# Block attention: three banks for maxima, four shared ones for scores, and ScalarE as the only reader of the results' bank

**Trace summary.** How to read it: one execution, slowest core, us unless ns; L and a number is a source line. 1 busy time by engine, 2 the same in 40 slices (tenths; PEclk the granted TensorE clock), 3 DMA queues, 4 the chain that set the end, 5 groups by cost and what they waited for, 6 DMA issues and landing times. The chain is left out here.

```text
span 1953.7 us, 35776 instructions
## 1 busy us (share of the span) xinstructions
PE 1691.5 (87%) x12958; PEld 1383.7 (71%) x12958; DVE 1205.7 (62%) x2677; ACT 895.1 (46%) x1805; POOL 619.3 (32%) x571
## 2 busy tenths in 40 slices
PE   5879999999999568879999769889994499999991
PEld 4666666666666447858888635569993499999991
DVE  4566776676667666655555358766665556566543
ACT  2305656666666444443333256544441144444433
POOL 1340000000003645567777424433330212333111
PEclk9889999999999779999999979999997599999996
DMA  5795422443240481024444263001114113333214
GB/s 189 267 168 78 78 52 47 63 78 62 47 62 27 146 273 44 34 62 72 71 74 68 41 151 87 1 1 44 44 44 173 35 34 121 94 95 85 79 15 172
DMA packets 143785, 164.91 MB, mean 84 GB/s; under 512 B 70794, under 2 KB 115968, under 8 KB 143616
## 3 DMA queue, kind: packets, MB, share of 16 engines
q1 hardware_dynamic: 107968, 111.60, 21.5%
q0 software_dynamic: 28544, 47.35, 11.3%
q10 hardware_dynamic: 7104, 3.67, 1.2%
HBM read 104.75 MB, written 61.08 MB: 85 GB/s over the span
## 5 line engine op out<-in xcount | busy, mean ns | idle before, releaser
L772 DVE TENSOR_REDUCE att_neg_max<-att_m_ps 128x1 f32<-128x320 f32 x496 | 230.3, 486 | 123.6 <-PE att_m_ps L519 115.8
L1897 PE MATMUL silu_h_ps<-silu_xT,silu_w_part 128*128 128x320 f32 x1536 | 236.8, 313 | 0.9 <-DVE silu_xT L1993 0.9
L1897 PEld LDWEIGHTS silu_h_ps<-silu_xT,silu_w_part 128*128 128x128 f32 x1536 | 227.3, 189 | 2.1 <-DVE silu_xT L1993 1.3
L519 PE MATMUL att_m_ps<-att_k,att_q 96*128 96x384 f32 x496 | 199.7, 411 | 11.8 <-DMA att_q<-qk 4.2
L905 POOL DMA_DIRECT2D att_q<-att_max_row x40 | 20.2, 505 | 435.8 <-DVE att_max_row L780 435.7
L519 PEld LDWEIGHTS att_m_ps<-att_k,att_q 96*128 96x128 f32 x496 | 94.2, 190 | 72.8 <-DVE att_neg_max L772 29.5
L1862 POOL DMA_INDIRECT summed<-silu_y,all_table x40 | 64.1, 1603 | 256.8 <-DVE silu_y L2033 153.8
L1623 POOL DMA_INDIRECT part<-layer_xT,all_table x72 | 119.3, 1658 | 59.4 <-DVE layer_xT L1744 44.7
L1909 PE MATMUL silu_y_ps<-silu_w_part,silu_h_part 128*128 128x256 f32 x960 | 117.9, 285 | 2.2 <-DVE silu_w_part L2009 2.2
L1909 PEld LDWEIGHTS silu_y_ps<-silu_w_part,silu_h_part 128*128 128x128 f32 x960 | 117.3, 194 | 2.5 <-DVE silu_w_part L2009 2.5
L715 ACT ACTIVATE att_prob_g<-att_g_ps 128x512 f32<-128x512 f32 (+1 forms) x128 | 74.6, 582 | 88.4 <-PE att_g_ps L561 85.3
(11 more groups left out here) (315 smaller groups left out, 4021.6 us busy)
## 6 DMA issues: line engine op xcount, KB each, us to landing
experts_w<-in_dram SPq DMA_DIRECT2D x24, 1024.0 KB, 8.4
qk<-qkv_part POOLq DMA_DIRECT2D x32, 512.0 KB, 3.5
att_k<-qk SPq DMA_DIRECT2D x192, 64.0 KB, 2.3
att_q<-qk SPq DMA_DIRECT2D x168, 64.0 KB, 3.9
v<-qkv_v POOLq DMA_DIRECT2D x8, 544.0 KB, 4.9
att_v<-v SPq DMA_DIRECT2D x8, 544.0 KB, 5.3
qkv_x<-in_dram SPq DMA_DIRECT2D x8, 512.0 KB, 5.6
rows<-att_context SPq DMA_DIRECT2D x8, 512.0 KB, 5.3
```

Of the source, the lines that this page charges most:

```text
L519: nc.tensor.matmul(bank[:, 0:2 * LOCAL].rearrange("p (a n) -> p a n", a=2), q[b][0:MROW, x, :], local_and_global(b, x), start=True, stop=T ...
L772: ins = nc.vector.tensor_reduce(neg_max[b][:, x - 1:x], bank[:, 0:LOCAL + 2 * BLK], AX.X, ALU.max, negate=True)
L1897: mm = nc.tensor.matmul(h_ps[u % 2][a][:, :], w12_part[f % RING][wp][:, a, k, :], xT[s][xp][:, k, rows], start=(i == 0), stop=(i == 3 * KD ...
```

**Timings so far.**

| what | value |
|---|---|
| median of three runs | 1957.84 us (1955.69 to 1966.75) |
| profiled execution, its own time and its span | 1955.44 us, 1953.7 us |
| busy over the span: PE, DVE, ACT, POOL | 87%, 62%, 46%, 32% |
| busy between 500 and 560 us (attention): PE, DVE, ACT | 58.64, 41.62, 37.92 us of 60 |
| one maximum on DVE, 320 and 512 wide (L772, L774) | 486 ns, 685 ns |
| one exponential on ACT of global and of local scores (L715, L719) | 582 ns, 584 ns |
| the two half-height exponentials (L722, L723) | 0.38 us each |
| one exponential of a full step (L707) | 1023 ns |
| copy of turned results to the context (L375), on ACT and on DVE | 217 ns, 218 ns (medians) |
| granted TensorE clock between 200 and 620 us | 1.00 of full speed |

**Reference program.**

```python
scale = 1 / sqrt(16)                       # q, k, v: heads of hidden @ W.T + b, in 64 blocks of 64
first_ctx = attend(q[0],  all keys, all values)      # full rows, likewise the last block
second_ctx = attend(q[1], keys of blocks 0, 1, 2, 63)        # likewise the last but one
inner = q[l] @ keys of blocks l-1, l, l+1            # l = 2 .. 61
first_band, last_band = q[l] @ k[0], q[l] @ k[63]
aw = softmax(concat([first_band, inner, last_band]) * scale)
mid_ctx = aw @ values of the same blocks
x = layernorm(hidden + ctx)
```

**Modification.** The banks are dealt anew: three for maxima instead of two, and one group of four for all scores. A full step takes half of the four in turn; a band step takes bank 0 or 1 in turn for the global scores and always banks 2 and 3 for the local ones. Each product waits for the reader of the bank it is about to write. All copies out of the results' bank, raw and turned, are made by ScalarE; before, VectorE made the raw ones and every other turned one. After the last pair the normalisations that GpSimd made go to VectorE and ScalarE, in a new order.

```diff
-        m_ps = [m.ps(f"m_ps{i}", [P, 512]) for i in range(2)]
-        g_ps = m.ps("g_ps", [P, 4, P])
-        b_ps = [m.ps(f"b_ps{i}", [P, 2, 4, P]) for i in range(2)]
+        m_ps = [m.ps(f"m_ps{i}", [P, 512]) for i in range(3)]
+        s_ps = m.ps("s_ps", [P, 4, 4, P])
...
+        def banks_of(i):
+            if i >= DB:
+                return None, slice(2 * (i % 2), 2 * (i % 2) + 2)
+            return i % 2, slice(2, 4)
+
+        def written(i):
+            own, two = banks_of(i)
+            return ([] if own is None else [own]) + list(range(4))[two]
...
-        NORM_BY = {"dve": (1, 4, 7, 10), "pool": (2, 5, 8, 11, 14), "act": (0, 3, 6, 9, 12, 13, 15, 16)}
+        NORM_BY = {"dve": (1, 3, 5, 7, 9, 11, 13), "act": (0, 2, 4, 6, 8, 10, 12, 14, 15, 16)}
...
-                bank = m_ps[u % 2]
+                bank = m_ps[u % 3]
...
-                if u >= 2:
-                    pe.wait_ge(m_reduced, u - 1)
+                if u >= 3:
+                    pe.wait_ge(m_reduced, u - 2)
...
+            readers = {}
+
+            def bank_read(bank):
+                if bank in readers:
+                    pe.wait_ge(*readers[bank])
...
             def scores(g, third):
...
                 l0, nb = 1 + 4 * i, blocks_of(i)
+                bank_read(order[third])
...
-                    if g > 0:
-                        pe.wait_ge(g_exp, e * DB + i)
-                    nc.tensor.matmul(g_ps[:, 0:nb, :], kg[b][0:ROWS, :], q[b][0:ROWS, l0:l0 + nb, :],
+                    nc.tensor.matmul(s_ps[:, own, 0:nb, :], kg[b][0:ROWS, :], q[b][0:ROWS, l0:l0 + nb, :],
                                      start=True, stop=True).then_inc(g_done, 1)
+                    readers[own] = g_exp, e * DB + i + 1
                 elif third == 1:
-                    if g >= 2:
-                        pe.wait_ge(exp_done, g - 1)
...
                     mm.then_inc(s_done, 1)
+                    for bank in order[1:]:
+                        readers[bank] = exp_done, g + 1
...
         @block.scalar
...
+            def keep(w):
+                e, n = divmod(w, OUTS)
+                tiles = slice(ENDS, ENDS + 2) if n == DB else tiles_of(n)
+                act.wait_ge(out_turned, w + 1)
+                turned = o_ps[:, (1 + w % 2) * P:(2 + w % 2) * P].rearrange("p (n a d) -> p n a d", n=2, a=2)
+                nc.scalar.copy(context[:, tiles, e:H:PAIRS, :], turned[:, 0:tiles.stop - tiles.start, :, 0:VW]).then_inc(kept, 1)
+
+            def out(g):
+                w = finished(g)
+                if w is None:
+                    return
+                act.wait_ge(pv_done, g + 1)
+                if results(g - 1) > 0:
+                    act.wait_ge(out_turned, results(g - 1))
+                nc.scalar.copy(raw[w % 2][:, :], o_ps[:, 0:P]).then_inc(o_out, 1)
...
             for g in range(TOTAL):
                 x = g % 2
+                out(g - 2)
+                if finished(g - 3) is not None:
+                    act.wait_ge(pv_done, g - 1)
+                    keep(finished(g - 3))
                 if g % STEPS >= DB:
-                    keep_even(g)
                     act.wait_ge(s_done, g + 1)
...
         @block.vector
...
-                for at in units[:1]:
-                    maximum(*ms, at)
-                out(g - 2)
-                w = finished(g - 3)
-                if w is not None and w % 2 == 1:
-                    dve.wait_ge(pv_done, g - 1)
-                    keep(dve, nc.vector.tensor_copy, w)
-                for at in units[1:]:
+                for at in units:
                     maximum(*ms, at)
...
         @block.gpsimd
...
             join(DB)
-            for n in NORM_BY["pool"][1:]:
-                normalise(n)
```

More of the change, by code:

```diff
@@ L291, in attend @@
         s_done, exp_done, pv_done, o_out = m.sem("s_done"), m.sem("exp_done"), m.sem("pv_done"), m.sem("o_out")
-        out_turned, kept_by = m.sem("out_turned"), [m.sem(f"kept_by_{a}") for a in ("act", "dve")]
+        out_turned, kept = m.sem("out_turned"), m.sem("kept")
         hidden_in = [m.sem(f"hidden_in{i}") for i in range(2)]
@@ L297, in attend @@
             "eps_set", "parted", "aggregated", "std_done", "inv_done", "shift_done"))
-        normed = {by: m.sem(f"normed_by_{by}") for by in ("dve", "pool", "act")}
+        normed = {by: m.sem(f"normed_by_{by}") for by in ("dve", "act")}
         row_turned, row_copied, stored = m.sem("row_turned"), [m.sem(f"row_copied{i}") for i in range(2)], m.sem("stored")
@@ L367, in products @@
                     inv_sum[n % INVERSES][:, j, :].rearrange("p (h a) -> p h a", a=1).broadcast_to([P, H, HD]))
[L369 to L375, removed]
         def copy_rows(eng, copy, n):
@@ L536, in scores @@
                 b = e % 2
-                both = b_ps[i % 2][:, :, :, :]
+                own, two = banks_of(i)
+                both = s_ps[:, two, :, :]
+                order = written(i)
                 if i >= DB:
                     s = i - DB
-                    if third == 0:
-                        if s == 0:
-                            row_there(e, PARTS - 1)
-                        pe.wait_ge(exp_done, g - 1)
-                    flat = both.rearrange("p a l t -> p (a l t)")
+                    if third == 0 and s == 0:
+                        row_there(e, PARTS - 1)
                     for j in ((0,), (1, 2), (3,))[third]:
-                        mm = nc.tensor.matmul(flat[:, 2 * j * P:2 * (j + 1) * P], keys(b, 8 * s + 2 * j),
+                        if j % 2 == 0:
+                            bank_read(order[j // 2])
+                        mm = nc.tensor.matmul(both[:, j // 2, 2 * (j % 2):2 * (j % 2) + 2, :], keys(b, 8 * s + 2 * j),
                                               q[b][0:ROWS, 0:NBLK:NBLK - 1, :], start=True, stop=True)
@@ L550, in scores @@
                         mm.then_inc(s_done, 1)
+                        for bank in order:
+                            readers[bank] = exp_done, g + 1
                     return
                 l0, nb = 1 + 4 * i, blocks_of(i)
+                bank_read(order[third])
                 if third == 0:
@@ L579, in results_read @@
                     pe.wait_ge(o_out, results(g - 1))
-                for w in range(max(results(g - 2) - 2, 0), results(g - 2)):
-                    kept(pe, w)
+                if results(g - 2) > 0:
+                    pe.wait_ge(kept, results(g - 2))
             def values(g):
@@ L642, in idle_products @@
                 for _ in range(n):
-                    nc.tensor.matmul(g_ps[:, 0, :], ident[:, :], ident[:, :], start=True, stop=True)
+                    nc.tensor.matmul(s_ps[:, 0, 0, :], ident[:, :], ident[:, :], start=True, stop=True)
             idle_products(36)
@@ L690, in normalise @@
                 ins.then_inc(normed["act"], 1)
-            def keep_even(g):
-                w = finished(g - 3)
[L695 to L698, removed]
             for g in range(TOTAL):
                 x = g % 2
+                out(g - 2)
+                if finished(g - 3) is not None:
+                    act.wait_ge(pv_done, g - 1)
+                    keep(finished(g - 3))
                 if g % STEPS >= DB:
-                    keep_even(g)
                     act.wait_ge(s_done, g + 1)
@@ L707, in _ @@
                     ins = nc.scalar.activation(prob_f[x][:, :, :].rearrange("p l t -> p (l t)"),
[L708 removed]
+                                               s_ps[:, banks_of(g % STEPS)[1], :, :].rearrange("p a l t -> p (a l t)"), ACT.Exp)
                 else:
@@ L714, in _ @@
                         act.wait_ge(pv_done, g - 1)
-                    nc.scalar.activation(prob_g[x][:, 0:nb, :], g_ps[:, 0:nb, :], ACT.Exp).then_inc(g_exp, 1)
-                    keep_even(g)
+                    globals_in, two = banks_of(n)
+                    both = s_ps[:, two, :, :]
+                    nc.scalar.activation(prob_g[x][:, 0:nb, :], s_ps[:, globals_in, 0:nb, :], ACT.Exp).then_inc(g_exp, 1)
                     act.wait_ge(s_done, g + 1)
                     own, tiles = (slice(1, 3), slice(0, 2)) if nb == 4 else (slice(1, 2), slice(0, 2))
-                    nc.scalar.activation(prob_b[x][:, :, own, :], b_ps[x][:, :, own, :], ACT.Exp)
+                    nc.scalar.activation(prob_b[x][:, :, own, :], both[:, :, own, :], ACT.Exp)
@@ L720, in _ @@
                     upper = slice(0, 2) if nb == 4 else slice(1, 2)
                     lower = slice(0, 2) if nb == 4 else slice(0, 1)
-                    nc.scalar.activation(prob_b[x][BLK:P, upper, 3, :], b_ps[x][BLK:P, upper, 3, :], ACT.Exp)
-                    ins = nc.scalar.activation(prob_b[x][0:BLK, lower, 0, :], b_ps[x][0:BLK, lower, 0, :], ACT.Exp)
+                    nc.scalar.activation(prob_b[x][BLK:P, upper, 3, :], both[BLK:P, upper, 3, :], ACT.Exp)
+                    ins = nc.scalar.activation(prob_b[x][0:BLK, lower, 0, :], both[0:BLK, lower, 0, :], ACT.Exp)
@@ L724, in _ @@
```

(49 more changed lines are left out.)

5 lines of the change are left out of this document (removed).

**After the run.** Run time went down by 3.0%.

The changed kernel takes 1901.22 us (median of four runs, 1897.68 to 1902.42); its ratio to the kernel before is 0.9696, with a 95% interval of 0.9664 to 0.9728. The profiled execution took 1901.66 us, its span is 1899.9 us.

What follows compares the result with a forecast made beforehand. TensorE's instruction stream was taken to pace attention's 192 steps, about 500 us. Gains of 16 us in full steps, 5 in band steps and perhaps 2 at the end led to 1936 us, range 1917 to 1957.

Steps and rivals of the forecast that it cites:

- The direction and the full steps: Attention's full-row steps: the third bank lets TensorE run one maximum further ahead; about 0.28 us a step, 56 steps, 16 us.
- VectorE's 1.91 us for four maxima: Full-row steps: VectorE works 1.91 us of every 2.36 on four maxima; a step should fall to that plus small gaps.
- The band steps: Attention's 128 band steps: from 2.65 us on average to a 2.55 us loop, about 10 us, discounted to 5.
- the new limit: Band steps: ScalarE becomes their limit, its exponentials with both copies making about 2.4 us.
- the loop through the shared banks: Band steps: TensorE waits for the exponentials before; three exponentials, 1.35 us, plus about 1.2 us to the last score, 2.55 us.
- handshakes: Band steps: the reason given for discounting the gain of about 10 us to 5.
- The shared banks: Band steps: local scores lie in the same two banks every step, so TensorE must wait for the exponentials before.
- The slow side: Shared banks and ScalarE's queue add up: band step 2.9 us, 32 us lost against 18 won, 1972 us; slower 0.13.
- The end: End of attention: GpSimd's normalisations, 9.69 us for eight tiles, go to faster engines; stores still need issue time; perhaps 2 us.
- VectorE's copies: In attention's steps, VectorE loses a 0.28 us copy and half of a 0.22 us one.

**Why the prediction was wrong in size.**

The change took 58 us off, 1959.1 to 1901.2 us, where 22 us were forecast. The main cause is that it removed two stalls of TensorE at once. One was on the second bank for maxima. The other was at the transposition of results, which waited for copies out of the results' bank that came late: VectorE's raw copy stood behind a maximum, and ScalarE's turned copies behind an exponential. A band step fell from 2.731 to 2.465 us, a full one from 2.422 to 2.005 us. In the band steps the first stall hid most of the second. With the third bank and the old copies the band step was 2.674 us, and TensorE's listed waits ahead of the transposition grew from 5.5 to 26.9 us of 360. With the new copies on ScalarE and two banks for maxima it was 2.623 us. Alone they gave 0.06 and 0.11 us, together 0.27 us.

**The direction and the full steps.** The prediction said that the third bank lets TensorE run ahead and that a step of the full rows falls by 0.28 us, 16 us in all. Right in mechanism: with two banks for maxima, all else changed, the full step is back at 2.373 us. The size was off: it fell by 2.422 - 2.005 = 0.42 us, times 56 about 23 us. The step that failed was to take VectorE's 1.91 us for four maxima, plus small gaps, as the floor. The 1.91 us held a wait of its own: in the trace the four start 0.41, 0.62 and 0.40 us apart. Without it the same four rows span 1.68 us, since a row of 0.487 us is followed by the next after (1.68 - 0.487) / 3 = 0.40 us.

**The band steps.** Here lies most of the miss: 5 us were forecast, and 128 x (2.731 - 2.465) = 34 us came. The term left out the stall at the transposition altogether, and three parts of it were wrong in size. The step before was put at 2.65 us; the 2.59 us that were read are the shorter of two steps that alternate, 2.59 and 2.73 us, and the mean is 2.73 us. ScalarE was taken for the new limit, with 2.4 us from the sum of its exponentials and copies. It is not: one more copy of 0.28 us on ScalarE in every band step changed nothing (1901.4 us). The sum of row lengths overstates its work, for the two copies together, 0.25 and 0.21 us long, hold it only 0.26 us from the start of the first to the start of the next exponential. The right term was the loop through the shared banks, from the last exponential over TensorE's local products back to the first. Its link on TensorE was sized at 1.2 us, as 0.78 us between two rows and the whole length of the product before them, 0.4 us; but in the changed kernel the next row starts 0.11 us after that product's, and the link measures 1.01 us. The loop is 1.01 + 1.38 + 0.05 = 2.44 us, not 2.55. Half of the gain was then taken off for handshakes, which no run shows.

**The shared banks.** The prediction feared them, and they do cost: with only the second of the two local banks shared, the band step falls to 2.382 us and the whole to 1891.3 us. That is 0.08 us a step, not the 0.17 us that TensorE's wait shows, because TensorE's own program is the next limit: one more product of 0.22 us on TensorE costs 0.20 us a step there, and 0.13 us in the changed kernel. The Trainium skill says in "Perfetto Trace Analysis", section "Matmuls", that independent groups of matmuls should rotate through different banks so that their emptying overlaps the next group's matmuls; these two kernels agree, and give the price.

**The slow side.** The forecast rival, ScalarE's queue and the shared banks adding up to a band step of 2.9 us, did not happen. The rows of the changed kernel show why: ScalarE makes both copies and the global exponential from 286.60 to 287.46 us, while TensorE's local products run from 286.75 us until ScalarE can start on them at 287.76 us.

**The end.** 2 us were forecast as gain from moving GpSimd's normalisations. With them moved back the kernel takes 1901.3 us against 1901.2 us: nothing that shows. Instead the stretch from the last exponential to the next stage grew from 39.7 to 45.2 us. VectorE and GpSimd take turns on the last results through four buffers, and the last pair's steps, 56.0 us before and 47.5 us after, now run ahead of them and leave the rest of the waiting to the end. With seven buffers the stretch is 39.1 us.

**VectorE's copies.** The prediction counted them as 0.28 us and half of 0.22 us of load. The load was not the point; the step that failed is that the forecast had no engine wait for them. With the changed banks and the copies of before, the kernel takes 1931.0 us; with the raw copy moved ahead of VectorE's first maximum 1919.6 us; with the raw copies on ScalarE and only half of the turned ones on VectorE 1904.0 us. TensorE's transposition waits for the raw copy and for the turned copy behind it. Behind a maximum the raw copy starts 0.89 us into the step. With it moved ahead, 0.135 us a band step remain, and the trace puts them on ScalarE's turned copies, which there stand behind the global exponential: in 29 of 36 such steps the transposition follows 0.22 or 0.23 us after their end, and these steps take 2.70 us, against 2.43 us for those whose turned copy VectorE makes. No run moved ScalarE's turned copies alone, so this part is read from the trace and not shown by an experiment. The Trainium skill says in "PSUM — Partial Sum Buffer", section "Engine vs sequencer instructions", that the queues of ScalarE and VectorE are strictly first in, first out; the rows agree, since in them no copy starts before the maximum or the exponential ahead of it.

**What to carry to other kernels.**

When two stalls lie in one step of an in-order stream, price them together: taking one away lets the other grow into its place, so neither shows its worth alone. Size a stage by the starts of successive rows in a stretch without waits, not by adding row lengths, and follow every wait that a new buffer plan makes around its whole loop. A small read that another engine needs at once belongs at a place in a stream that has nothing late ahead of it, even if the engine looks the busier one; and when an engine waits for several reads, look at which of them ends last.

**What the runs showed of the hardware that was not expected.**

Rows of one engine overlap in the records: ScalarE's copy of 0.25 us is followed after 0.15 us, its 0.21 us copy after 0.11 us, and VectorE's maxima of 0.487 us after 0.40 us. The Trainium skill has this in "Perfetto Trace Analysis", section "Optimizing Scalar/DVE Operations": the profiled latency includes a write acknowledgement that overlaps the next instruction. The rows agree with the overlap; its cause no run here shows. A wait of TensorE of 0.17 us, once taken away, gave 0.08 us a step, for part of what stood behind it took its place.
